# One stage for the router's threshold search, the compaction and the shared expert

### What does this kernel compute?

```python
h = h + attention_0(layernorm(h))
x = layernorm(h).reshape(n, d)                        # n = 2176, d = 192
scores = sigmoid(x @ gate_weight.T)                   # 16 experts
topk_score, topk_ids = top_k(scores.T, 272)
xg = x[topk_ids]
out = (silu(xg @ Wg.T) * (xg @ Wu.T)) @ Wd.T          # each expert, width 768
out = out * topk_score[..., None]
y = zeros((n, d)).at[topk_ids].add(out)
shared = (silu(x @ Ws_g.T) * (x @ Ws_u.T)) @ Ws_d.T   # width 384
h = h + y + shared
h = h + attention_1(layernorm(h))
h = h + lookup_ffn(layernorm(h))
```

### Which lines change?

`route_stage` and `compact_stage` become `select_stage`.

- The search has 30 steps. Its bits start at 2^29, and two threshold buffers take turns.
- The shared expert is cut into 144 single matrix products of 272 columns (96 of gate and up, 48 of the output projection, which now gives feature-major slices). They are issued 3 after each count, some in the compaction, and 3 after each one-hot tile. VectorE adds the output into h itself.
- The transposes of the rows, two tiles at a time, are issued in the first 15 steps. A row in DRAM is 208 values wide: 192 features and the 16 scores. The weight of an expert's output is read from the gathered row.
- `y` is filled with zeros from SBUF by four transfers, and the weights of experts 0 and 1 are loaded in this stage.
- The compaction has 18 one-hot tiles of 128 tokens, and 2 values for each token, of which the index is made, in place of 5.

```diff
-def route_stage(nc, sb, ps, sem, dram, const, xn, score, thr):
...
-def compact_stage(nc, sb, ps, sem, dram, const, score, thr, index, weight):
...
+def select_stage(nc, sb, ps, sem, dram, const, hT, xn, index, w_gu, w_d):
...
+    NT2, NTILE, V, PW, NB = 16, 18, 2, (SW + 1) // 2, 4
+    STEPS = 30
...
+        xrow = [sb(st, f"se_xrow{j}", [S, BPS, D + E]) for j in range(2)]
+        blank = sb(st, "se_blank", [128, T * D // 512])
...
+        sel = sb(st, "se_sel", [128, SL + 16])
...
+        p_o = ps(st, "se_p_o", [DK, SL])
+        p_x = ps(st, "se_p_x", [S, 2, D])
+        p_a = ps(st, "se_p_a", [128, 512])
+        p_t = ps(st, "se_p_t", [128, 512])
+        p_r, p_tot = p_a[:, 0:SL], p_a[:, SL:SL + 1]
+        p_cnt, p_off = p_a[:, SL + 2:SL + 4], p_a[:, SL + 4:SL + 5]
+        p_scoreT = p_t[0:S].rearrange("p (q r) -> p q r", q=BPS)
+        p_slotT = p_t[:, 0:NTILE * E].rearrange("p (t e) -> p t e", e=E)
+        p_val = p_t[0:SW, NTILE * E:NTILE * E + 3 * V * E]
...
+        y = dram["y"].rearrange("(p a) d -> p (a d)", p=128)
...
         @block.sync
         def _(sp):
...
+            for u in range(2):
+                sp.dma_start(w_gu[u][:], dram["we_gu"][u]).then_inc(s_w, 16)
+                sp.dma_start(w_d[u][:], dram["we_d"][u]).then_inc(s_w, 16)
+            sp.wait_ge(s_c, 1)
+            for a in range(4):
+                sp.dma_start(y[:, a * T * D // 512:(a + 1) * T * D // 512], blank[:]).then_inc(s_y, 16)
+            for j in range(NSL):
+                sp.wait_ge(s_row, j + 1)
+                sp.dma_start(rows[:, j], xrow[j % 2][:]).then_inc(s_stored[j % 2], 16)
+            sp.wait_ge(s_w, 64)
+            sp.wait_ge(s_y, 64)
+            for u in range(2):
+                sp.wait_ge(s_stored[u], 16 * NSL // 2)
 
         @block.gpsimd
         def _(pool):
...
+            pool.memset(blank[:], 0.0).then_inc(s_c, 1)
+            pool.memset(ones[:], 1.0).then_inc(s_c, 1)
+            pool.memset(zero[:], 0.0).then_inc(s_c, 1)
+            pool.memset(sel[:, SL:SL + 16], -1.0).then_inc(s_c, 1)
+            pool.memset(slot_b[:], -2.0).then_inc(s_c, 1)
+            pool.tensor_copy(val[:, :, 0], tile_no[:]).then_inc(s_c, 1)
+            pool.tensor_copy(val[:, :, 1], lane[:]).then_inc(s_c, 1)
+            pool.wait_ge(s_c, 7)
+            pool.tensor_copy(slot_b[:, 0:SW], slot_no[:]).then_inc(s_c, 1)
+            pool.wait_ge(s_div, 1)
+            for t in range(NTILE):
+                if t >= NB:
+                    pool.wait_ge(s_use, t - NB + 1)
+                pool.tensor_tensor(now[t % NB][:], div[:, t].unsqueeze(3).broadcast_to([128, E, 3, V]),
+                                   val[:, t].unsqueeze(1).unsqueeze(1).broadcast_to([128, E, 3, V]),
+                                   ALU.mult).then_inc(s_now, 1)
...
         @block.scalar
         def _(act):
+            def row_part(h):
+                j, half = h // 2, h % 2
+                act.wait_ge(s_xp, h + 1)
+                if j >= 2:
+                    act.wait_ge(s_stored[j % 2], 16 * (j // 2))
+                act.copy(xrow[j % 2][:, 2 * half:2 * half + 2, 0:D], p_x[:]).then_inc(s_x, 1)
+                if half:
+                    act.wait_ge(s_scoreT, 1)
+                    act.wait_ge(s_x, h + 1)
+                    act.copy(xrow[j % 2][:, :, D:D + E], p_scoreT[:, :, j * E:(j + 1) * E]).then_inc(s_row, 1)
+
             act.wait_ge(s_logit, 1)
...
+            act.activation(score[:], p_r, ACT.Sigmoid).then_inc(s_score, 1)
+            row_part(0)
+            row_part(1)
+            for u in range(FSC * NSL):
+                act.wait_ge(s_gu, u + 1)
+                if u >= 2:
+                    act.wait_ge(s_hid, u - 1)
+                act.activation(sg[u % 2][:], p_g[u % 2][:], ACT.Silu).then_inc(s_sg, 1)
+                for h in range(gated_in_step(u) + 1, min(gated_in_step(u + 1) + 1, 2 * NSL)):
+                    row_part(h)
...
         @block.vector
         def _(dve):
...
+            def gated(u):
+                j, f = u // FSC, u % FSC
+                dve.wait_ge(s_sg, u + 1)
+                if j >= 2:
+                    dve.wait_ge(s_down, KD * (j - 1))
+                dve.tensor_tensor(hid[j % 2][:, f, :], sg[u % 2][:], p_u[u % 2][:], ALU.mult).then_inc(s_hid, 1)
+
+            def shared(w):
+
+                j, k = w // KD, w % KD
+                dve.wait_ge(s_down, w + 1)
+                dve.tensor_tensor(hT[:, k, cols(j)], p_o[:], hT[:, k, cols(j)], ALU.add).then_inc(s_add, 1)
+
+            def side_work():
+                for j in range(NSL + 1):
+                    for f in range(FSC):
+                        if j < NSL:
+                            yield lambda u=FSC * j + f: gated(u)
+                    for k in range(KD):
+                        if j:
+                            yield lambda w=KD * (j - 1) + k: shared(w)
...
+            dve.tensor_copy(cand[0][:], bit_i[:, 0:1]).then_inc(s_cand, 1)
+            dve.wait_ge(s_score, 1)
+            for b in range(STEPS):
+                mine, following = cand[b % 2], cand[1 - b % 2]
+                dve.wait_ge(s_cand, b + 1)
+                dve.tensor_scalar(hit[:], score[:], mine[:].bitcast(F32), None, ALU.is_ge, ALU.add,
+                                  accum_out=cnt[:, 0:1]).then_inc(s_cnt, 1)
+                dve.tensor_tensor(ahead[:], mine[:], bit_i[:, b + 1:b + 2], ALU.bitwise_or).then_inc(s_ahead, 1)
+                if b in (2, 3, 4) or (b >= 6 and b % 6 != 5):
+                    beside(1)
+                dve.wait_ge(s_tot, b + 1)
+                dve.scalar_tensor_tensor(drop[:], p_tot, CAP - 0.5, bit_f[:, b:b + 1], ALU.is_lt,
+                                         ALU.mult).then_inc(s_drop, 1)
+                dve.wait_ge(s_drop, b + 1)
+                dve.wait_ge(s_ahead, b + 1)
+                dve.tensor_tensor(following[:], ahead[:], drop[:], ALU.bitwise_xor).then_inc(s_cand, 1)
+            dve.wait_ge(s_cand, STEPS + 1)
+            dve.wait_ge(s_c, 8)
+            t32 = cand[STEPS % 2][:].bitcast(F32)
             dve.tensor_scalar(above[:], score[:], t32, None, ALU.is_gt, ALU.add,
                               accum_out=cnt[:, 0:1]).then_inc(s_cnt, 1)
             dve.tensor_scalar(equal[:], score[:], t32, None, ALU.is_equal, ALU.add,
                               accum_out=cnt[:, 1:2]).then_inc(s_cnt, 1)
...
+            dve.wait_ge(s_cnt, STEPS + 2)
             step(dve.tensor_tensor_scan(run[:], ones[:], equal[:], 0.0, ALU.mult, ALU.add))
+            beside(1)
...
+            beside(1)
...
+            step(dve.scalar_tensor_tensor(run[:], run[:], p_off, taken[:], ALU.add, ALU.mult))
+            dve.tensor_scalar(sel[:, 0:SL], run[:], -1.0, None, ALU.add).then_inc(s_slot, 1)
+            beside(1)
...
+            step(dve.tensor_scalar(r1[:], p_slotT, float(SW), None, ALU.is_ge))
+            step(dve.tensor_scalar(r2[:], p_slotT, float(2 * SW), None, ALU.is_ge))
...
             for j in range(2):
...
+                step(dve.scalar_tensor_tensor(place[:, :, :, j], r1[:], float(-SW), p_slotT, ALU.mult, ALU.add))
             for r in range(3):
                 step(dve.tensor_scalar(div[:, :, :, r], r1[:], float(r), None, ALU.is_equal))
...
+            dve.sem_inc(s_div, 1)
+            for t in range(NTILE):
+                if t >= NB:
+                    dve.wait_ge(s_use, t - NB + 1)
+                dve.tensor_tensor(
+                    hot[t % NB][:].rearrange("p e (c two) -> p e c two", two=2),
+                    slot_b[:].rearrange("p (c two) -> p c two", two=2).unsqueeze(1).broadcast_to([128, E, PW, 2]),
+                    place[:, t].unsqueeze(2).broadcast_to([128, E, PW, 2]),
+                    ALU.is_equal).then_inc(s_hot, 1)
+                beside(1)
+            beside(FSC * NSL)
...
         @block.tensor
         def _(pe):
...
+            def gate_up(u):
+                j, f = u // FSC, u % FSC
+                for p, w in ((p_g, w_g), (p_u, w_u)):
+                    for k in range(KD):
+                        if u >= 2 and p is p_g and k == 0:
+                            pe.wait_ge(s_hid, u - 1)
+                        mm = pe.matmul(p[u % 2][:], w[:, k, f * 128:(f + 1) * 128], xn[:, k, cols(j)],
+                                       start=(k == 0), stop=(k == KD - 1))
+                        if p is p_u and k == KD - 1:
+                            mm.then_inc(s_gu, 1)
+                        yield
+
+            def down(w):
+
+                j, k = w // KD, w % KD
+                for f in range(FSC):
+                    if f == 0:
+                        pe.wait_ge(s_hid, FSC * (j + 1))
+                        if w:
+                            pe.wait_ge(s_add, w)
+                    mm = pe.matmul(p_o[:], w_d_sh[:, f, k * DK:(k + 1) * DK], hid[j % 2][:, f, :],
+                                   start=(f == 0), stop=(f == FSC - 1))
+                    if f == FSC - 1:
+                        mm.then_inc(s_down, 1)
```

(210 more changed lines are left out.)

125 lines of the change are left out of this document (12 added, 113 removed).

### What does the profiler show before the change?

The page is one execution under the profiler, slowest core; times in us unless marked ns, Lnnn a source line. Parts: engine busy times, 40 slices in busy tenths (PEclk is TensorE's granted clock), DMA queues, the critical chain, the costliest instruction groups (busy, mean ns, idle before and its releaser), DMA issues. The chain is left out here.

```text
span 1781.2 us, 27022 instructions
## 1 busy us (share of the span) xinstructions
PE 1451.3 (81%) x10214; PEld 874.7 (49%) x10214; DVE 931.7 (52%) x2186; ACT 568.4 (32%) x1220; POOL 330.3 (19%) x371
## 2 busy tenths in 40 slices
PE   1988999997993966999996569862437999999998
PEld 0642777773773955777775235332232333333332
DVE  3333255554344911122211355568846888888886
ACT  0212334332221010111111000022445767676765
POOL 4510000001000866322232101213440000000000
PEclk9975599995996578999999569765668999999999
DMA  9200000000010054453353100038732000000100
GB/s 221 65 1 1 1 2 2 3 3 0 20 38 19 1 146 94 104 124 90 91 119 78 38 0 1 1 85 129 111 79 79 16 24 16 24 19 25 27 9 8
DMA packets 64403, 85.31 MB, mean 48 GB/s; under 512 B 33083, under 2 KB 53467, under 8 KB 62379
## 3 DMA queue, kind: packets, MB, share of 16 engines
q1 hardware_dynamic: 54677, 71.15, 17.3%
q0 software_dynamic: 8336, 8.37, 2.6%
q10 hardware_dynamic: 1260, 4.06, 1.0%
HBM read 65.06 MB, written 18.49 MB: 47 GB/s over the span
## 5 line engine op out<-in xcount | busy, mean ns | idle before, releaser
L1773 DVE TENSOR_TENSOR mx_hw<-mx_gelu,mx_p_w 128x436 f32<-128x436 f32 x640 | 347.3, 603 | 79.1 <-PE mx_p_w L1841 77.2
L1745 ACT ACTIVATE mx_gelu<-mx_p_h 128x436 f32<-128x436 f32 x640 | 292.5, 539 | 132.6 <-PE mx_p_h L1827 132.6
L1841 PE MATMUL mx_p_w<-mx_wts,mx_sel 96*128 96x436 bf16 x640 | 225.8, 353 | 6.5 <-DMA mx_wts<-wt 6.5
L1827 PE MATMUL mx_p_h<-zmov,w1mov 99*128 99x436 bf16 x640 | 224.6, 351 | 7.8 <-DVE mx_sel L1765 7.8
L1841 PEld LDWEIGHTS mx_p_w<-mx_wts,mx_sel 96*128 96x128 bf16 x640 | 62.2, 97 | 193.8 <-DVE mx_hw L1773 132.5
L1803 PE MATMUL mx_p_c<-mx_hw,mx_w 128*32 128x436 f32 x1280 | 149.9, 540 | 0.3 <-DVE mx_hw L1773 0.3
L1150 DVE TENSOR_TENSOR ex_hid<-ex_sg,ex_p_u 128x272 f32<-128x272 f32 x96 | 42.1, 438 | 179.5 <-ACT ex_sg L1139 179.5
L1186 PE MATMUL ex_p_y<-ex_w_d,ex_hid 128*91 128x192 f32 (+1 forms) x576 | 99.6, 333 | 29.2 <-DVE ex_hid L1150 15.3
L1179 PE MATMUL ex_p_g<-ex_xT,ex_w_gu 96*128 96x272 f32 x384 | 105.9, 399 | 8.9 <-issue 8.9
L1186 PEld LDWEIGHTS ex_p_y<-ex_w_d,ex_hid 128*91 128x91 f32 (+1 forms) x576 | 91.4, 161 | 38.7 <-DVE ex_hid L1150 22.2
L1117 POOL DMA_INDIRECT y<-ex_yo,index x48 | 72.3, 1507 | 198.3 <-DVEq L1158 161.7
(11 more groups left out here) (286 smaller groups left out, 2385.9 us busy)
## 6 DMA issues: line engine op xcount, KB each, us to landing
ex_w_gu<-in_we_gu SPq DMA_DIRECT2D x16, 1152.0 KB, 7.7
ex_w_d<-in_we_d SPq DMA_DIRECT2D x16, 576.0 KB, 9.2
mx_wts<-wt SPq DMA_DIRECT2D x40, 163.5 KB, 3.1
wt<-lk_wT SPq DMA_DIRECT2D x17, 384.0 KB, 4.7
zmov<-z_parts SPq DMA_DIRECT2D x6, 544.0 KB
w1mov<-w_parts SPq DMA_DIRECT2D x6, 512.0 KB
x<-in_pix ACTq DMA_DIRECT2D x2, 1080.0 KB, 30.2
x<-in_pix SPq DMA_DIRECT2D x2, 1080.0 KB, 34.5
```

Of the source, the lines that this page charges most:

```text
L1745: act.activation(g[m % CG][:], p_h[at % 3][:], ACT.Gelu_apprx_tanh).then_inc(s_g, 1)
L1773: dve.tensor_tensor(hw[m % 8][:], g[m % CG][:], p_w[at % 3][:], ALU.mult).then_inc(s_hw, 1)
L1827: pe.matmul(p_h[at % 3][:], w1mov[:, s, c * 128:(c + 1) * 128], zmov[:, s, cols(t)], start=True, stop=True).then_inc(s_ph, 1)
L1841: pe.matmul(p_w[at % 3][:], sel[:, c % 8, :], wts[:, 2 * s + c // 8, :], start=True, stop=True).then_inc(s_pw, 1)
```

### How long did it take before?

| | |
|---|---|
| time, median of 3 runs | 1786.46 us (1783.76 to 1791.86) |
| profiled execution, its own time | 1783.18 us |
| its span in the profile | 1781.2 us |
| TensorE busy, share of the span | 1451.3 us, 81% |
| VectorE busy | 931.7 us, 52% |
| ScalarE busy | 568.4 us, 32% |
| GpSimd busy | 330.3 us, 19% |
| mean granted TensorE clock | 0.855 of full speed |
| router's scores, first matmul to last | 442.2 to 451.8 us |
| first wide product of an expert | 640.56 us |
| search: one count of hits (VectorE), 32 | 0.50 us, and 0.08 us for the sum |
| search: or, compare, or on 128x1 (VectorE), 32 each | 0.16, 0.21 and 0.16 us |
| shared expert: gate product on VectorE, 24 | 0.44 us |
| shared expert: output projection (TensorE) | 36.9 us in all |
| one-hot tile (VectorE), 32 | 1.30 us |

### Did it help?

The kernel now needs 3.4% less time.

The changed kernel takes 1726.84 us, the median of 4 runs (1723.45 to 1736.35), against 1786.03 us for the kernel before: 0.966 of its time, with a 95% interval of 0.9637 to 0.9683. The profiled execution took 1723.45 us, its span is 1721.6 us.

What follows compares the result with a forecast made beforehand. Two serial stages: a search bound by TensorE (93% busy), then a compaction with idle TensorE. Terms 62 + 4 + 14 + 44 + 3 + 6.5 = 133.5 us replace 187.3, saving about 54: 1732 us, range 1716 to 1752.

Steps and rivals of the forecast that it cites:

- The reason: Search to one-hot tiles: TensorE work moves from the full stretch into the idle one, saving about 54 us.
- The shared expert's work: Shared expert's products in the new stage: not less in columns; one product of 272 columns takes 0.46 us.
- The search: Thirty search steps make 62 us; score transposes and stores behind the early loads add 4.
- Steps with row transposes: Search, 15 steps: three products, the count and row transposes take some 2.3 us a step.
- steps without: Later search steps, without row transposes: 1.75 us each, where VectorE's chain is as long.
- Four transposes: Row transposes in 15 search steps: about 0.65 us a step.
- The small operations: Compaction's small operations lose their wider tiles and three-part scores: 14 us.
- The tiles and the index: 18 one-hot tiles 39 us, some loss of clock there 5, index and stage end 3.
- A tile with three products: One-hot tiles: 13 of 18 carry 3 products, about 2.5 us each.
- The wait for the gather: After the gather: first transposes come 6.5 us later, as no weights compete.
- experts and merge: Stages after the gather: experts and merge keep their work.
- The way to the other side: Search steps and 13 tiles: TensorE granted clock 0.50, about 45 and 20 us, time 1797 us; slower had 0.02.

### Why was the prediction right in its time, and wrong in its reason?

The forecast was 1732 us with a range of 1716 to 1752, and 1726.84 us came out. Its sum and its reason are less good than that.

**The reason.** The prediction said that the change moves TensorE's work from a full stretch (the search, 93% busy) into an idle one (the compaction and the one-hot tiles), and treated that as the source of the gain. This step fell: the move is worth a fifth. The stretch from the first count of the search to the first transposes of gathered rows shrank from 186.5 to 115.4 us, by 71.1. With all the shared expert's products put back into the search it takes 129.6 us, so the move accounts for 14.2, and the time is then 1729.7 us, only 2.9 more. With the shared expert left out of both kernels, so that there is nothing to move, the time still goes from 1768.3 to 1702.9 us. Nor were the one-hot tiles idle: in the kernel before TensorE was busy 41.4 of 43.4 us there, at clock 0.50. Idle was the compaction before them.

**The main cause** is less serial work behind the search. Measured with all the products put back into the search, so that nothing is moved, 46.7 of the 71.1 us lie there: the one-hot tiles, 18 at 128 tokens in place of 32 at 68, go from 43.4 to 25.1 us; the small operations between threshold and tiles from 21.8 to 10.4; the gather, without the weight loads beside it, from 15.6 to 7.3; the end of a stage, 8.7 us, is gone. No one of them is half of that. The two kernels without the shared expert differ there by 46.4 us. The tiles and the weight loads were also undone alone. Fourteen tiles put back as zeros cost 22.0 us of the time, of which part is the clock, since the search before them was 7.2 us longer with the same code. The weights loaded beside the gather again lengthen it by 9.3 us. The small operations and the end of the stage were not undone one by one.

**The shared expert's work.** The prediction said that it is not less in columns. This step was wrong: its output projection went from 96 products of 192 columns to 48 of 272, and TensorE's time for it from 36.9 us to 26.3 with all products in the search. That is about as much as the search is then shorter, 86.8 in place of 97.1 us. What two steps fewer, a second buffer for the rows and a shorter chain on VectorE add in a search that TensorE fills was not measured. Without the shared expert the search goes from 71.8 to 53.7 us, but the kernel before then waits 14.3 us for its row stores, a wait that it doesn't have when whole.

**The terms of the sum.** From the first products to the first transposes of gathered rows the prediction had 133.5 us; the trace has 115.4 from the first count on.

- The search was put at 62 us, and 4 more for score transposes and stores; it took 57.3 with both. Steps with row transposes were put at 2.3 us and take 2.12 in the mean, a wait included; steps without at 1.75, and they take 1.71. Four transposes cost 0.33 us, not 0.65, and the count 0.14 to 0.17, not 0.25. The row store does queue behind the early loads, and TensorE waits 2.11 us for it once; with the loads late it doesn't, and the search takes 55.1 us.
- The small operations were put at 14 us and took 10.6.
- The tiles and the index were put at 47 us with the stage's end, 5 of it for lost clock; they took 40.2, at a mean granted clock of 0.95. A tile with three products takes 2.15 us, not 2.5.
- The wait for the gather was put at 6.5 us, and 5.6 us were measured.

**What was left out.** The prediction said that experts and merge keep their work, and took the early start of the gathers as a plain gain. From the first row transposes to their last output product the experts took 333.7 us in place of 327.6, 6.1 us longer. With the weights of the first two experts loaded beside the gathers, as before, they take 328.2 us, so this belongs to the early load: the third expert waits 16.5 us and not 13.7 for an output buffer, and in this execution it resumes at half clock. In three other variants with the early load the experts took 329.7, 332.6 and 330.4 us. A gain of 9.3 us at the gather leaves 3.2 us of the time, which is not clear of noise.

That 1732 stood so near to 1726.84 is partly luck. The sum saved 17.3 us too little in the stretch (53.8 in place of 71.1). Against that stood 11.5 us that it didn't have: the longer experts, a stretch that began 5.0 us later, and 0.4 us behind the experts.

**The way to the other side** was that TensorE would be granted half clock in the search and the tiles, 65 us dearer, for 1797 us. In the changed kernel it was granted 1.00 in the search and 0.95 in the tiles. In the profiled execution with 14 more tiles the search had 0.89 and took 64.5 us in place of 57.3, so the mechanism exists, there at a ninth of its feared price.

### What carries over to other kernels?

When a change both overlaps two pieces and shortens them, run both kernels without the overlapped piece: what is left of the difference was never overlap. Then read the waits of the bare kernels: here one of them waited 14.3 us for a store that the whole kernel hides. A transfer taken off a critical wait is a gain only up to the next wait that is bound by something else; here the third expert waits for the first scatter, which comes behind 48 gathers, and the longer wait cost clock on top in two of four profiles.

### What did the runs show of the hardware that was not expected?

What a TensorE product cost hung here on the work around it. Sixteen one-hot products take 0.69 us at full clock between the shared expert's products and 1.3 us alone, at 0.50, though TensorE is busy 23.64 of 25.0 us there. So leaving out the shared expert saved only 25.0 of the 186.5 us before, where its products had filled most of 97.1: the bare search ran at a mean clock of 0.53, and waited 14.3 us for stores.

GpSimd and VectorE hold each other up. In the changed kernel GpSimd's product for a tile (128x96) takes 0.34 us when VectorE is idle beside it, and 0.76 us when it falls into a one-hot tile; against four tiles of VectorE in a row it takes 3.27 us and ends 0.20 us after them:

```profile
532.38 0.34 POOL L890 TENSOR_TENSOR se_now<-se_div,se_val 128x96 bf16<-128x96 bf16 x1 [4.25 <-PE se_p_t L1115]
...
558.31 0.76 POOL L890 TENSOR_TENSOR se_now<-se_div,se_val 128x96 bf16<-128x96 bf16 x1 [1.45 <-PE se_p_t L1115]
...
560.17 3.42 DVE L1008 TENSOR_TENSOR se_hot<-se_slot_b,se_place 128x1472 bf16<-128x1472 bf16 x4
560.52 3.27 POOL L890 TENSOR_TENSOR se_now<-se_div,se_val 128x96 bf16<-128x96 bf16 x1 [1.45 <-PE se_p_t L1115]
```

VectorE's tile itself takes 0.91 us here and took 1.30 us before, where GpSimd was busy 38.5 of 43.4 us beside it; without the shared expert in the changed kernel, with GpSimd busy 17.1 of 25.0 us, it takes 0.99. The Trainium skill ("SBUF — State Buffer", section "Who interferes with whom") says that a VectorE instruction with two inputs in SBUF contends with a GpSimd instruction that reads SBUF. By that rule, the trace agrees: 0.34 us became 3.27.
